# A recommendation tower on one core: one field moved from one-hot picking to gathering, with operand chunks padded apart and row reads split up

### Which function is being tuned?

```python
e = jnp.stack([tbl_0[ids[:, 0]], tbl_1[ids[:, 1]],
...
], axis=1)                                        # 2048 x 39 x 64
delta = jnp.einsum('uf,bfe->bue', inner_w, e)     # inner_w is 128 x 39
z = jnp.sum(delta * delta, axis=-1)               # 2048 x 128
h = jnp.concatenate([z, dense_ctx], axis=1)       # 2048 x 144
h = jnp.maximum(h @ W_top1 + b_top1, 0.0)         # 512
h = jnp.maximum(h @ W_top2 + b_top2, 0.0)         # 256
y = h @ W_top3
```

### What does the change do?

The 22nd field becomes a gathered one: 21 fields are picked and 18 gathered. The units of the last three fields, not two, are ordered by halves. `moved` has 16 chunks of 512 elements with four elements of gap between them, and all its reads have rows of 512 elements. For pairs 0 and 1 the rows 16 to 20 are read one by one, each as soon as its unit is stored. The turns and late reads get new places.

```diff
-SELECTED = 22
+SELECTED = 21
 TURN_BEHIND_UNIT = {3: (0, 0), 5: (0, 1), 7: (0, 2), 9: (0, 3), 10: (0, 4),
                     12: (1, 0), 14: (1, 1), 16: (1, 2), 18: (1, 3), 19: (1, 4),
-                    20: (2, 0), 22: (2, 1), 24: (2, 2), 26: (2, 3), 27: (2, 4),
-                    29: (3, 0), 30: (3, 1), 32: (3, 2), 34: (3, 3), 35: (3, 4),
-                    36: (4, 0), 37: (4, 1), 39: (4, 2), 40: (4, 3), 41: (4, 4), 42: (5, 0)}
-TURN_BEHIND_CHUNK = {(0, 2): (5, 1), (0, 11): (5, 2), (1, 2): (5, 3), (1, 5): (5, 4), (1, 11): (6, 0),
-                     (2, 2): (6, 1), (2, 11): (6, 2), (3, 2): (6, 3), (3, 5): (6, 4), (3, 11): (7, 0),
-                     (4, 2): (7, 1), (4, 11): (7, 2), (5, 2): (7, 3), (5, 5): (7, 4)}
-STRAIGHT = ()
-EARLY_READS = {13: (0, "gathered"), 23: (1, "gathered"), 32: (0, "head"), 34: (1, "head"),
-               39: (0, "next"), 40: (1, "next"), 42: (0, "last"), 43: (1, "last")}
+                    21: (2, 0), 23: (2, 1), 25: (2, 2), 27: (2, 3), 28: (2, 4),
+                    30: (3, 0), 31: (3, 1), 33: (3, 2), 35: (3, 3), 36: (3, 4),
+                    37: (4, 0), 39: (4, 1), 40: (4, 2)}
+TURN_BEHIND_CHUNK = {(0, 2): (4, 3), (0, 8): (4, 4), (0, 14): (5, 0), (1, 5): (5, 1), (1, 14): (5, 2),
+                     (2, 5): (5, 3), (2, 8): (5, 4), (3, 2): (6, 0), (3, 8): (6, 1), (3, 14): (6, 2),
+                     (4, 5): (6, 3), (4, 11): (6, 4), (5, 2): (7, 0), (5, 8): (7, 1), (6, 2): (7, 2),
+                     (6, 5): (7, 3), (6, 8): (7, 4)}
+EARLY_READS = {13: ((0, "gathered"),), 22: ((1, "gathered"),), 32: ((0, "head"),), 33: ((1, "head"),),
+               34: ((0, 16), (1, 16)), 35: ((0, 17), (1, 17)), 37: ((0, 18), (1, 18)), 38: ((0, 19), (1, 19)),
+               39: ((0, 20), (1, 20))}
 LATE = (6, 7)
-LATE_BEHIND_CHUNK = {(5, 1): (6, (0, 1, 2, 3, 4)), (6, 1): (7, (0, 1, 2, 3, 4))}
+LATE_BEHIND_CHUNK = {(5, 1): (6, (0, 1, 2, 3, 4)), (6, 5): (7, (0, 1, 2)), (6, 11): (7, (3, 4))}
...
-    sequence = [(k, g) for k in range(S - 2) for g in range(2)] + [(S - 2, 0), (S - 1, 0), (S - 2, 1), (S - 1, 1)]
+    sequence = [(k, g) for k in range(S - 3) for g in range(2)] + [(k, g) for g in range(2) for k in range(S - 3, S)]
...
-    RUNS = 4
+    PAD = 4
...
-        moved = sb("moved", [P, 2, E, P], F32)
+        moved = sb("moved", [P, 2, CHUNKS, BANK + PAD], F32)
...
         def read_rows(engine, q, f0, f1, done):
             for h in range(2):
-                to = moved[UP * h + f0:UP * h + f1, q % 2, :, :]
-                of = rows_dram[q, f0:f1, E * h:E * (h + 1), :]
-                runs = HEAD if f1 - f0 == 1 else RUNS
-                engine.dma_start(to.rearrange("f (a e) b -> f a (e b)", a=runs),
-                                 of.rearrange("f (a e) b -> f a (e b)", a=runs)).then_inc(done, 16)
+                engine.dma_start(moved[UP * h + f0:UP * h + f1, q % 2, :, 0:BANK],
+                                 rows_dram[q, f0:f1, E * h:E * (h + 1), :].rearrange("f (c e) b -> f c (e b)", e=CHUNK_E)
+                                 ).then_inc(done, 16)
...
             def load_quarter(q, r):
...
                         sp.dma_start(
-                            moved[UP * h + f0:UP * h + f1, q % 2, es, :].rearrange("f e b -> f (e b)"),
-                            rows_dram[q, f0:f1, E * h + es.start:E * h + es.stop, :].rearrange("f e b -> f (e b)")
+                            moved[UP * h + f0:UP * h + f1, q % 2, cs, 0:BANK],
+                            rows_dram[q, f0:f1, E * h:E * (h + 1), :].rearrange(
+                                "f (c e) b -> f c (e b)", e=CHUNK_E)[:, cs, :]
                             ).then_inc(loaded[q % 2][r], 16)
...
                 for h in range(2):
                     rows = slice(UP * h, UP * h + F)
                     last = nc.tensor.matmul(work[:, 2 * (n % IN_WORK) + h, :], w_sb[rows, :],
-                                            moved[rows, q % 2, c * CHUNK_E:(c + 1) * CHUNK_E, :].rearrange(
-                                                "f e b -> f (e b)"), start=True, stop=True)
+                                            moved[rows, q % 2, c, 0:BANK], start=True, stop=True)
                 last.then_inc(delta_ready, 1)
```

More of the change, by code:

```diff
@@ L222, in reads_of @@
             return (whole > 0) + sum(len(fields_of(g)) for g in gs if len(fields_of(g)) < TURN)
-        EARLY_DMAS = 2 * (1 + 1 + 2 + reads_of(range(TURNS)))
+        EARLY_DMAS = 2 * (1 + S - HEAD + reads_of(range(TURNS)))
         def all_kept(engine, units):
@@ L301, in keep_turn @@
                 first = S + g * TURN
[L302 to L310, removed]
                 sp.dma_start(rows_dram[q, first:first + n, :, :].rearrange("f p b -> p f b"),
@@ L315, in load_quarter @@
                 if r == 0:
-                    all_kept(sp, (UNITS - 1, UNITS - 2) if q >= QH else (UNITS - 3, UNITS - 4))
+                    all_kept(sp, (UNITS - 1, UNITS - 2, UNITS - 3) if q >= QH else (UNITS - 4, UNITS - 5))
                     if q not in LATE:
@@ L319, in load_quarter @@
                 sp.wait_ge(delta_ready, (q - 2) * CHUNKS + (r + 1) * CQ)
-                es = slice(r * E // QUARTERS, (r + 1) * E // QUARTERS)
+                cs = slice(r * CQ, (r + 1) * CQ)
                 top, cut = (S, 16) if q in LATE else (F, 32)
@@ L489, in _ @@
                     split_mid(k + 2)
-                if u in EARLY_READS:
-                    q, what = EARLY_READS[u]
+                for q, what in EARLY_READS.get(u, ()):
                     if what == "gathered":
@@ L496, in _ @@
                         read_rows(act, q, 0, HEAD, early_loaded[q])
-                    elif what == "next":
-                        all_kept(act, (unit_at[S - 3, 0], unit_at[S - 4, 0]))
-                        read_rows(act, q, HEAD, S - 2, early_loaded[q])
-                    else:
-                        all_kept(act, (unit_at[S - 2, 0], unit_at[S - 1, 0]))
-                        for f in (S - 2, S - 1):
-                            read_rows(act, q, f, f + 1, early_loaded[q])
+                    else:
+                        all_kept(act, (unit_at[what, 0],))
+                        read_rows(act, q, what, what + 1, early_loaded[q])
             act.wait_ge(mlp_loaded, 16 * MLP_LOADS)
@@ L619, in _ @@
                             dve.wait_ge(flat_step, done)
-                if g == 1 and k + 2 < S:
+                if g == 1 and k + 2 < S - 1:
                     split_low(k + 2)
+                if (k, g) == (S - 2, 0):
+                    split_low(S - 1)
             for q in range(PAIRS):
@@ L676, in product @@
                 if q in LATE and c == 0:
-                    pe.wait_ge(late_loaded[q % 2], 16 * 2 * (
-                        sum(reads_of(gs) for p, gs in LATE_BEHIND_CHUNK.values() if p == q)
-                        + sum(len(fields_of(g)) for p, g in STRAIGHT if p == q)))
+                    pe.wait_ge(late_loaded[q % 2], 16 * 2 * sum(
+                        reads_of(gs) for p, gs in LATE_BEHIND_CHUNK.values() if p == q))
                 at_least(pe, squared, n - IN_WORK + 1)
```

### What did one profiled run look like?

How to read it: one execution, slowest core, us unless ns; L and a number is a source line. 1 busy time by engine, 2 the same in 40 slices (tenths; PEclk the granted TensorE clock), 3 DMA queues, 4 the chain that set the end, 5 groups by cost and what they waited for, 6 DMA issues and landing times.

```text
span 479.3 us, 8643 instructions
## 1 busy us (share of the span) xinstructions
PE 455.1 (95%) x3304; PEld 230.1 (48%) x3304; DVE 345.6 (72%) x577; ACT 215.2 (45%) x314; POOL 311.0 (65%) x280
## 2 busy tenths in 40 slices
PE   3999999999999999999994989999999999999986
PEld 1555555555555455554552444345454554445444
DVE  5798677776667767667683406977988898989891
ACT  2222222222223221221210018877979788887872
POOL 4787778777777777788788777777777772000000
PEclk9999999999999999999998899879999999999998
DMA  5967666998688946699632436866867758780000
GB/s 165 278 188 218 176 176 162 163 243 218 179 203 136 275 119 176 124 218 174 191 87 64 95 84 155 175 153 131 179 152 172 147 113 150 131 139 10 0 3 0
DMA packets 64301, 70.94 MB, mean 148 GB/s; under 512 B 10072, under 2 KB 52262, under 8 KB 62436
## 3 DMA queue, kind: packets, MB, share of 16 engines
q1 hardware_dynamic: 54956, 55.68, 46.3%
q0 software_dynamic: 8704, 8.93, 9.5%
q10 hardware_dynamic: 600, 5.78, 7.8%
HBM read 49.56 MB, written 20.79 MB: 147 GB/s over the span
## 4 chain that ended last, share of the span: by engine, by line
POOL 42%; PE 34%; issue 12%; DVE 7%; DMA 4%; ACT 2%; ACTq 0%; DVEq 0%
POOL emb L411 42%; PE work L683 19%; DVE onehot L573 6%; PE hid L710 5%; PE work L654 3%; PE hid L703 2%; PE turn L666 2%; DMA moved<-rows_dram 2%; ACT onehot L456 1%; DMA emb<-tbl,idx 1%; DMA idx<-idx_of 1%; PE hid L697 1%; PE work L703 1%; PE work L719 1%; PE hid L729 0%
## 5 line engine op out<-in xcount | busy, mean ns | idle before, releaser
L411 POOL DMA_INDIRECT emb<-tbl,idx x272 | 310.3, 1141 | 87.5 <-issue 82.6
L654 PE MATMUL work<-onehot,parts 125*64 125x512 bf16 x2256 | 250.6, 382 | 0.0
L654 PEld LDWEIGHTS work<-onehot,parts 125*64 125x64 bf16 x2256 | 126.2, 110 | 116.0 <-issue 5.5
L573 DVE TENSOR_TENSOR onehot<-onehot 128x1024 f32<-128x1024 f32 x119 | 145.8, 1225 | 40.1 <-ACT onehot L456 28.8
L549 DVE TENSOR_SCALAR onehot<-ids_all,row_of 125x1024 bf16<-125x1024 f16 x384 | 156.7, 480 | 11.6 <-PE work L654 11.5
L456 ACT ACTIVATE onehot<-work 128x1024 f32<-128x1024 f32 x127 | 122.3, 1027 | 21.7 <-PE work L683 14.4
L683 PE MATMUL work<-moved,w_sb 39*128 39x512 f32 x512 | 125.2, 621 | 3.1 <-DMA moved<-rows_dram 1.9
L435 ACT COPY stage<-work 128x512 f32<-128x512 f32 x44 | 25.8, 587 | 195.4 <-PE work L654 195.4
L683 PEld LDWEIGHTS work<-moved,w_sb 39*128 39x128 f32 x512 | 46.6, 189 | 59.9 <-issue 48.1
L532 DVE TENSOR_TENSOR table<-table,parts 125x512 f32<-125x512 f32 (+1 forms) x22 | 16.3, 740 | 33.8 <-ACT parts L424 33.8
L537 DVE TENSOR_TENSOR parts<-table,parts 125x512 bf16<-125x512 f32 (+1 forms) x22 | 16.3, 740 | 31.9 <-ACT parts L429 28.9
(11 more groups left out here) (37 smaller groups left out, 62.0 us busy)
## 6 DMA issues: line engine op xcount, KB each, us to landing
rows_dram<-stage SPq DMA_DIRECT2D x44, 256.0 KB
ids_all<-ids_fp SPq DMA_DIRECT2D x21, 512.0 KB, 5.6
rows_dram<-turned_sb SPq DMA_DIRECT2D x32, 256.0 KB, 5.8
moved<-rows_dram SPq DMA_DIRECT2D x32, 256.0 KB
emb<-tbl,idx POOLq DMA_INDIRECT x272, 4.7
moved<-rows_dram ACTq DMA_DIRECT2D x8, 512.0 KB
table<-tbl SPq DMA_DIRECT2D x14, 224.0 KB
table<-tbl SPq DMA_DIRECT2D x8, 280.0 KB
```

The costliest lines, as they stand in the source:

```text
L411: nc.gpsimd.indirect_dma_start(emb[:, q % EMB_IN, f, h, :], None, tables[f][:], bass.IndirectOffsetOnAxis(ap=idx[:, 2 * q + h, f:f + 1], a ...
L573: nc.vector.tensor_tensor(whole, first, squares[:, n % SQ_IN, :], ALU.add).then_inc(added, 1)
L654: last = nc.tensor.matmul(work[E * h:E * (h + 1), u % 4, :], parts[:, k % TABLES_IN, part, c * E:(c + 1) * E], onehot[0:ROWS, n % RING, h ...
```

### How fast was the old version?

| | |
|---|---|
| time, median of 3 runs | 487.98 us (483.22 to 489.31) |
| the profiled execution | 481.07 us, span 479.3 us |
| busy in the span | PE 95%, DVE 72%, POOL 65%, ACT 45% |
| chain that ended last | POOL 42%, PE 34%, issue 12%, DVE 7%, DMA 4% |
| DMA | 64301 packets, 70.94 MB, mean 148 GB/s |

### What did the forecast say?

TensorE bounds the first stage and could gain about 26 us, but GpSimd's gathers leave some 8 us; 4 us are lost, 2 to 5 returned. The span was to end 6 to 12 us earlier: 478 us, between 468 and 487.

### Faster or slower?

Change in run time: +6.1%.

| | before | after |
|---|---|---|
| time, median | 488.64 us (4 runs, 483.22 to 497.23) | 507.81 us (4 runs, 504.57 to 508.45) |
| profiled execution, span | 481.07 us, 479.3 us | 507.74 us, 505.9 us |
| first product starts at | 287.73 us | 274.51 us |
| from there to the end of the span | 191.6 us | 231.4 us |

The change makes the kernel slower: the ratio is 1.061, 95% interval 1.053 to 1.069. Executions of one kernel fall into a faster and a slower group: the medians here take in all of them (they alone would give 1.039), the ratios and their intervals compare the faster ones. In the profiled executions the first stage became 13.2 us shorter; the product stage became 39.8 us longer.

The account below looks back on a forecast made before the run.

Parts of the forecast that it names:

- 20 blocks of six matmuls go: First stage: the dropped field is one of ten blocks in each half, saving 13.3 us of TensorE at 0.111 us a matmul.
- the 7.4 us between the last pick and the first product: Between the stages: a wait for the last rows' reading, expected nearly to go with two more units behind the last early read.
- the wait of the turns for gathers near the end of the first stage: End of first stage: 5.3 us in the chain of waits, expected to go because group (5, 0) leaves that stage.
- not 26: TensorE's products: it could reach any given product about 26 us earlier, before GpSimd's limit is counted.
- sixteen more gathers move the last one to about 420 us: GpSimd: at 1.02 + 0.30 us each, the last gather moves from 399.2 to about 420 us, landing near 425 us.
- a shorter first stage lets the gathers run at their faster rate for longer: GpSimd's gathers: the shorter first stage was to return 2 to 5 us.
- GpSimd will not let TensorE keep the gain: Product stage: later gathers turn all but some 8 us of TensorE's gain into a wait.
- 8 us of gain called free: Last turn, behind chunk (6, 8): reached at about 408 us, so some 8 us of gain stay and the rest becomes waiting.
- Near 14 us for the last turn's copy, its write and its late read: Behind the last turn: copy, 5.8 us write and late read priced like 7.4 us, against 10 us of products, lose 4 us.
- The sum of these terms: Whole kernel: the span should end 6 to 12 us earlier, with the 2 KB packets counted as nothing.
- The way to a slower kernel that was named: Late turns: smaller packets and many one-row reads delay gathers and late reads, about 496 us; chance 0.06 of over 2% slower.

### Why was the prediction wrong?

The kernel after is slower because TensorE waits in its product stage, and runs at half clock behind the waits. Two things make it wait: the sixteen added gathers come later than the turns that use them, and the last late read of the last pair is issued too late for that pair's first product. The product stage grew by 39.8 us (191.6 to 231.4): 20.5 us are waits, 4.52 + 1.69 + 6.23 us for gathers and 8.06 us for the late reads. Most of the rest is half clock: it was granted 0.50 for 12, 11 and 22 us behind the three longer waits, which costs some 22 us, an estimate from those lengths, against some 4 us for the 8 us at 0.50 in the kernel before.

With the same kernel but sixteen gathers fewer the time was 482.6 us against 480.6 us for the kernel before on that chip, and the gather waits of the product stage were gone. The wait ahead of the last pair stayed, at 8.42 us, so it hangs on the places of the last turn and read and not on the added gathers. With only that read issued early, from rows that were ready, the ratio to before was 1.021 (1.014 to 1.028) instead of 1.061. With everything changed but the moved field and the places that go with it the time was 484.9 us; with only the gaps and packets undone it stayed at 511.0 us (498.9 to 514.6).

Step by step:

- That 20 blocks of six matmuls go, 13.3 us of TensorE: right. The picks lost 14.3 us of busy time.
- That the 7.4 us between the last pick and the first product, a wait for reading, should nearly go: mis-sized. TensorE idled there 1.85 us, now 0.72. The 7.4 us stood in the chain of waits, which had gone over to the DMA while the last unit was still being picked. A length in the chain is not idle time of the engine that waits.
- That the wait of the turns for gathers near the end of the first stage goes, because group (5, 0) leaves that stage: wrong. That wait, of 6.60 us at 255 to 262 us, stood ahead of an earlier turn, that of group (4, 3). In the profiled execution after the change one of 6.73 us at 209 to 216 us took its place, ahead of the turn of group (3, 2); in two other runs with the same first stage there was none, but TensorE waited 4.5 and 4.8 us for a one-hot block, and the first product came at 270.8 and 270.1 us. So the first stage gave 13 to 18 us, not 26. Why one wait stands in for another was not taken apart.
- That sixteen more gathers move the last one to about 420 us, and that a shorter first stage lets the gathers run at their faster rate for longer, which returns 2 to 5 us: mis-sized, the return with the wrong sign. The last gather ended at 430.8 us, and the mean issue rose from 1141 to 1171 ns. (In three other runs with 288 gathers it ended between 417 and 426 us.)
- That GpSimd will not let TensorE keep the gain: right in direction, and the deciding step failed in how it was priced. Only the last turn was looked at, and 8 us of gain called free. That turn never waited: the last gather ended at 430.8 us, the turn stood at 441.44 us. The waits came at three turns before it, since each turn has its own place and its own gathers; what those waits cost had already moved the last turn back. With sixteen gathers fewer, and no such wait, it stood at 416.31 us.
- The sum had no term for the clock. The granted clock was 0.50 for 11 us behind the 6.23 us wait and for 22 us behind the 8.06 us one. With products repeated in those two waits it stayed at 1.00, and the product stage was 16.9 us shorter at unchanged useful work. The Trainium skill, in "TensorE: Matmul & The Clock Gate", section "HAM oscillation — how this bites in real kernels", describes a kernel whose work starts at the lower clock after its waits for a DMA, and counts half the throttled time as lost. The trace agrees with that behind the three longer waits: twelve matmul records of the product took 5.49 us behind the two longest and 2.85 us elsewhere, and the half, 16.5 of 33 us, is near the 16.9 us that came back. Behind the 1.69 us wait the clock stayed at 1.00.
- Near 14 us for the last turn's copy, its write and its late read against 10 us of products, another 4 us lost: mis-sized. From the turn to the first product of the last pair passed 18.9 us, against 10.8 us of products between them, so 8.06 us were lost, and 11 us of half clock besides. Of the 18.9 us the write, priced at 5.8 us, held the reads back until 8.3 us after its issue, and the reads, priced at 7.4 us, took 9.3 us from the first issue to the product. Issuing the last of these reads early, and from rows that were ready, still left 4.99 us: the late reads took 18.0 us from issue to product there, and 19.0 us with sixteen gathers fewer as well. They had been hidden before, being issued 19.5 us ahead and done in at most some 14 us.
- The sum of these terms: 8 us free, less 4, plus 2 to 5 make 6 to 9 us, not the 6 to 12 us that it states.
- The way to a slower kernel that was named, smaller packets and one-row reads that delay gathers and late reads, at about 496 us: the time came out on that side (and above 496 us), mainly for another reason. Gathers landed in 3.6 us after the change and 4.7 us before (medians), and with the gaps taken out the long waits stayed. The one-row reads may have a share in the late reads' length: a pair has four of them late where it had two, its late reads, issued together, took 5.7 to 6.0 us to issue where they took 1.4 us, and no run took that apart.

With sixteen gathers fewer and the last read early the ratio to before was 0.978 (0.965 to 0.992). The shorter first stage seems thus worth time, once the product stage waits less; as that run leaves out gathers and uses other rows, it is no version of the kernel. Not tried was another set of places for the turns with all 288 gathers. The last gather ended between 417 and 431 us in the four runs with 288; 3.6 us to land and the 45.7 us that lay, before the change, between chunk (6, 8), where the last turn now stands (433.6 us), and the end of the span (479.3 us) would make 466 to 480 us of span, an estimate without any wait of the late read; at that place such a wait would come on top.

### What carries over to other kernels?

Work moved from a busy engine to an idle-looking one must be checked against the schedule of every consumer, not only the last: write down when each group is needed and when its producer can have issued it. Price a TensorE wait of several us as the wait and half the half-clock stretch behind it; here that nearly doubled the loss. Price a reading by how long it takes from its first issue to its use, even where it is hidden: one that shows no wait can need most of its lead. And take idle times from the engine's own waits, not from the lengths in the chain.

### What did the runs show that was not expected?

One gather issue took 9.60 us, from 242.83 us on, while VectorE ran 29 one-hot comparisons without a break:

```profile
242.83 9.60 POOL L402 DMA_INDIRECT emb<-tbl,idx  x1 [0.30 <-issue]
```

```profile
241.13 11.70 DVE L535 TENSOR_SCALAR onehot<-ids_all,row_of 125x1024 bf16<-125x1024 f16 x29
```

It ended 0.4 us before that run of comparisons did; in the kernel before the longest such issue was 6.43 us, within a run of 30, and in the six experiments one issue at about the same place took 7.62 to 12.31 us. The Trainium skill, in "GPSIMD Engine Reference", section "8. Key points", says that GpSimd shares its SBUF interfaces with VectorE and meets contention with VectorE's instructions in a 2-port perf mode or with two SBUF inputs. That could be the cause here, but it is not shown: no run took VectorE's comparisons apart or changed their mode. The long issue is part of why the last gather came at 430.8 us and not at 420: sixteen more at 1.33 us are 21 us, and the mean issue rose from 1141 to 1171 ns, 8.6 us over 288.
